# A state-space stage with softplus in squared factors, the skip term on TensorE and normalisations on ScalarE

### What is the reference?

```python
xn = (x - mu) / sqrt(var + LN_EPS) * ln_gamma + ln_beta
xb, z = split(xn @ W_in.T)                 # 256 channels each
xc = silu(conv_b + causal_conv(xb, conv_w))  # 4 taps
ssm_p = xc @ W_x.T                         # 1 + 16 + 16 columns
dt_raw, Bp, Cp = ssm_p[..., :1], ssm_p[..., 1:17], ssm_p[..., 17:]
dt = softplus(dt_raw @ w_dt.T + b_dt)
h  = exp(dt * A) * h + (dt * xc) * Bp      # scan over 256 steps, 16 states per channel
y  = sum_n(h * Cp) + D_param * xc
x1 = layernorm(x + (x + y * silu(z)) @ W_out.T)   # as used further on, cut
```

### What does the change do?

Softplus: the degree-8 polynomial is written as the product of four factors (k u + m)^2 + q; ScalarE makes the squares from the exponential, and VectorE has four operations in place of nine. The skip term D * xc becomes a diagonal matrix (`diag_d`) multiplied into the state sum by TensorE. Two normalisations move to ScalarE as scale and bias, for which GpSimd also makes a shift; the statistics of the next sequence are taken ahead of unit 0. The bf16 parts take three operations on fewer partitions. Silu of the next sequence comes after the decays of unit 2 in place of before them.

```diff
+def log1p_quadratics():
+    c = log1p_coefficients()
+    k = float(c[-1]) ** (1 / 8)
+    pairs = [z for z in np.polynomial.polynomial.polyroots(c) if z.imag > 0]
...
+    return k, [(-k * float(z.real), (k * float(z.imag)) ** 2) for z in pairs]
...
@@ gpsimd @@
+            def affine(k):
+                nln[0] += 1
+                pool.wait_ge(var_ready, nln[0])
+                pool.tensor_scalar(nmean[:, k, :], mv[:, k, :, 0], -1.0, None, ALU.mult)
+                link(pool.tensor_scalar(rstd[:, k, :], mv[:, k, :, 1], EPS, None, ALU.add))
+                link(pool.tensor_tensor(rstd[:, k, :], rstd[:, k, :], half[:, :], ALU.pow))
+                pool.sem_inc(rstd_ready, 1)
+                pool.tensor_tensor(shift[:, k, :], nmean[:, k, :], rstd[:, k, :], ALU.mult).then_inc(affine_ready, 1)
...
@@ scalar @@
+            def normalise(k, dst, src):
+                naff[0] += 1
+                act.wait_ge(affine_ready, naff[0])
+                for r in range(R):
+                    ins = A(dst[:, r, :], src[:, r, :], ACT.Identity, scale=rstd[:, k, r:r + 1], bias=shift[:, k, r:r + 1])
+                return ins
...
-                A(sp_a, sp_a, ACT.Exp, scale=-1.0).then_inc(sp_ready, 1)
+                link(A(sp_a, sp_a, ACT.Exp, scale=-1.0))
+                act.sem_inc(sp_ready, 1)
+                for i, sq in enumerate(squares):
+                    A(sq, sp_a, ACT.Square, scale=SQK, bias=centre[:, i:i + 1]).then_inc(squared, 1)
...
+            for c in range(CH):
+                A(diag_d[:, c, :], ident[:, :], ACT.Copy, scale=col("d_param", c))
...
                 decays(b, 0)
+                if b + 1 < B:
+                    normalise(0, xn, xs_[:, b + 1]).then_inc(xn_ready, 1)
                 decays(b, 1)
+                if b >= 1:
+                    normalise(1, xs_[:, b - 1], xs_[:, b - 1]).then_inc(x1_ready, 1)
...
+                decays(b, 2)
                 if b + 1 < B:
                     silus(b + 1)
-                decays(b, 2)
-                if b + 1 < B:
                     softplus(b + 1)
                 decays(b, 3)
...
@@ tensor, state_sum @@
+                if u == 0:
+                    for c in range(CH):
+                        mm(M[:, c, 0:T], diag_d[:, c, :], xc[:, b % 2, c, :], start=True, stop=False)
...
@@ vector @@
-                link(TTN(bc_r[:, :], TT[0:96, 1, 0:T], p_, ALU.subtract))
-                link(nc.vector.tensor_copy(bc_m[:, :], bc_r[:, :]))
-                link(TTN(bc_r[:, :], bc_r[:, :], bc_m[:, :], ALU.subtract), False)
-                link(nc.vector.tensor_copy(p_[32:64, :], bc_m[32:64, :]))
-                nc.vector.tensor_copy(p_[64:96, :], bc_r[64:96, :]).then_inc(parts_ready, 1)
+                link(TTN(bc_r[0:64, :], TT[0:64, 1, 0:T], p_[0:64, :], ALU.subtract))
+                link(nc.vector.tensor_copy(p_[0:64, :], bc_r[0:64, :]))
+                TTN(p_[0:32, :], bc_r[0:32, :], p_[0:32, :], ALU.subtract).then_inc(parts_ready, 1)
...
-                link(TS(sp_q, sp_a, C1[-1], None, ALU.mult))
-                for c_ in C1[-2::-1]:
-                    link(STT(out=sp_q, in0=sp_q, scalar=c_, in1=sp_a, op0=ALU.add, op1=ALU.mult))
-                link(TTN(dt_[:, b % 2], sp_q, sp_p, ALU.add))
+                for i, sq in enumerate(squares):
+                    dve.wait_ge(squared, 4 * b + i + 1)
+                    link(STT(out=sq_0, in0=sq, scalar=SQ[i][1], in1=sq_0 if i else sp_a, op0=ALU.add, op1=ALU.mult))
+                link(TTN(dt_[:, b % 2], sq_0, sp_p, ALU.add))
...
-                for c in range(CH):
-                    link(STT(out=yv[:, c, :], in0=xc[:, b % 2, c, :], scalar=col("d_param", c), in1=M[:, c, 0:T],
-                             op0=ALU.mult, op1=ALU.add), c == CH - 1)
-                link(TTN(yv, yv, sz[:, b % 2], ALU.mult))
+                link(TTN(yv, M[:, :, 0:T], sz[:, b % 2], ALU.mult))
...
             for b in range(B):
+                if b + 1 < B:
+                    variance(0, xs_[:, b + 1])
+                    nln[0] += 1
                 unit(b, 0)
                 if b >= 1:
                     residual(b - 1)
-                if b + 1 < B:
-                    variance(0, xs_[:, b + 1])
-                if b >= 1:
-                    residual_done(b - 1)
-                if b + 1 < B:
-                    normed(b + 1)
+                    nln[0] += 1
                 unit(b, 1)
```

More of the change, by code:

```diff
@@ L46, in log1p_coefficients @@
     u = (np.cos(np.pi * (np.arange(n) + 0.5) / n) + 1) / 2
-    return [float(v) for v in np.polynomial.polynomial.polyfit(u, np.log1p(u) / u, 8)]
+    return np.polynomial.polynomial.polyfit(u, np.log1p(u) / u, 8)
+def log1p_quadratics():
+    c = log1p_coefficients()
+    k = float(c[-1]) ** (1 / 8)
+    pairs = [z for z in np.polynomial.polynomial.polyroots(c) if z.imag > 0]
+    pairs.sort(key=lambda z: abs(z))
+    assert len(pairs) == 4 and c[-1] > 0
+    return k, [(-k * float(z.real), (k * float(z.imag)) ** 2) for z in pairs]
 def column_layout():
@@ L135, in build @@
         shared = sb("shared", [P, 2 * FT * T])
-        sp_a, sp_p, sp_q = (shared[:, i * CH * T:(i + 1) * CH * T].rearrange("p (c t) -> p c t", c=CH) for i in range(3))
+        sp_a, sp_p, sq_3, sq_0 = (shared[:, i * CH * T:(i + 1) * CH * T].rearrange("p (c t) -> p c t", c=CH) for i in range(4))
         gT = shared[:, 1024:1024 + FT * T].rearrange("p (f t) -> p f t", f=FT)
@@ L161, in build @@
         bc_r = early[0:96, T:2 * T]
-        bc_m = early[0:96, 2 * T:2 * T + T // 2].bitcast(BF16)
         junk = early[:, :].bitcast(BF16)[:, 0:G]
@@ L179, in build @@
         wkb = avg[:, 0:NH * DV]
+        sq_1, sq_2 = (avg[:, 400 + i * CH * T:400 + (i + 1) * CH * T].rearrange("p (c t) -> p c t", c=CH) for i in range(2))
+        squares = (sq_0, sq_1, sq_2, sq_3)
+        diag_d = V[:, KC * CH:KC * CH + CH, :]
         cand = sb("cand", [P, 2, NSEG, 8])
@@ L224, in build @@
         phase = sb("phase", [P, 2])
+        centre = sb("centre", [P, 4])
+        nmean = sb("nmean", [P, 2, R])
+        shift = sb("shift", [P, 2, R])
         S = ctx.enter_context(nc.psum_tensor("S", [P, 4 * 512], F32))
@@ L255, in build @@
         sz_ready = sem("sz_ready"); ssm_ps = sem("ssm_ps"); bc_hi = sem("bc_hi"); sp_ready = sem("sp_ready")
+        squared = sem("squared"); affine_ready = sem("affine_ready")
         parts_ready = sem("parts_ready"); dt_ready = sem("dt_ready"); abar_ready = sem("abar_ready")
@@ L278, in build @@
         block = ctx.enter_context(nc.Block())
-        C1 = log1p_coefficients()
+        SQK, SQ = log1p_quadratics()
         MAGIC = 1.5 * 2.0 ** 23
@@ L378, in layernorm @@
                 pool.tensor_tensor(rstd[:, k, :], rstd[:, k, :], half[:, :], ALU.pow).then_inc(rstd_ready, 1)
+            def affine(k):
[6 more added lines that the diff above has]
+                pool.tensor_tensor(shift[:, k, :], nmean[:, k, :], rstd[:, k, :], ALU.mult).then_inc(affine_ready, 1)
             link(pool.memset(half[:, :], -0.5))
             layernorm(0)
+            for i in range(4):
+                link(pool.memset(centre[:, i:i + 1], SQ[i][0]))
             link(pool.memset(phase[:, 0:1], float(np.pi / 2)))
@@ L424, in _ @@
             link(next(w_less)())
+            affine(0)
             gap(0, w_less, 2)
-            layernorm(0)
             gap(1, u_less, 4)
@@ L436, in _ @@
             u_all = quarters(u_ph, u_ph, u_exp, ALU.mult)
+            affine(0)
             gap(4, w_all, 2)
-            layernorm(1)
-            layernorm(0)
+            affine(1)
             gap(5, w_all, 2)
@@ L461, in penalty @@
                 pool.wait_ge(rstd_ready, nln[0])
+                pool.wait_ge(affine_ready, 2 * (B - 1))
                 if b >= 2:
@@ L512, in link @@
                 act.wait_ge(act_step, n[0])
+            naff = [0]
+            def normalise(k, dst, src):
[4 more added lines that the diff above has]
+                return ins
             def normed(b):
@@ L567, in _ @@
             silus(0)
+            act.wait_ge(consts_set, 1)
             softplus(0)
             act.wait_ge(ld_ident, 32)
+            for c in range(CH):
+                A(diag_d[:, c, :], ident[:, :], ACT.Copy, scale=col("d_param", c))
             A(sel[:, :], sel_c[:, :], ACT.Copy).then_inc(params_ready, 1)
@@ L575, in _ @@
                 ins.then_inc(s4_fun, 1)
-            act.wait_ge(consts_set, 1)
             for b in range(B):
                 decays(b, 0)
+                if b + 1 < B:
+                    normalise(0, xn, xs_[:, b + 1]).then_inc(xn_ready, 1)
                 decays(b, 1)
+                if b >= 1:
+                    normalise(1, xs_[:, b - 1], xs_[:, b - 1]).then_inc(x1_ready, 1)
                 if b + 1 < B:
@@ L794, in state_sum @@
                     for j in range(UN):
-                        ins = mm(M[:, c, 0:T], ident[:, :], hst[:, u % 2, c, j, :], start=(u + j == 0),
```

(1 more changed line is left out.)

### What does the profiler show before the change?

How to read it: one execution, slowest core, us unless ns; L and a number is a source line. 1 busy time by engine, 2 the same in 40 slices (tenths; PEclk the granted TensorE clock), 3 DMA queues, 4 the chain that set the end, 5 groups by cost and what they waited for, 6 DMA issues and landing times.

```text
span 764.3 us, 8538 instructions
## 1 busy us (share of the span) xinstructions
PE 510.2 (67%) x2610; PEld 383.1 (50%) x2610; DVE 603.5 (79%) x1965; ACT 403.7 (53%) x662; POOL 146.1 (19%) x143
## 2 busy tenths in 40 slices
PE   2246458446766874584776879857978827695596
PEld 1134336335555542252553667734756726575386
DVE  3989999989988698798969898789897787654322
ACT  1729534236133253667457597477688473940152
POOL 0432013323010000231303313124013024100100
PEclk9758658779789996667697989998989968899689
DMA  7100000000007000000100000100000000000000
GB/s 251 51 0 1 0 0 1 0 0 1 0 4 258 0 1 1 0 1 1 32 2 0 1 0 1 41 0 1 2 0 1 8 0 1 1 1 8 0 1 7
DMA packets 6749, 13.07 MB, mean 17 GB/s; under 512 B 2237, under 2 KB 5418, under 8 KB 6314
## 3 DMA queue, kind: packets, MB, share of 16 engines
q1 hardware_dynamic: 6698, 12.48, 5.1%
HBM read 11.81 MB, written 0.52 MB: 16 GB/s over the span
## 4 chain that ended last, share of the span: by engine, by line
DVE 48%; PE 25%; ACT 12%; issue 9%; POOL 3%; DMA 1%; SPq 1%; DVEq 1%; POOLq 0%; ACTq 0%
DVE cand L1313 6%; PE M L1024 6%; DVE big L1389 6%; PE TT L1013 6%; DVE big L1125 5%; DVE big L1131 4%; DVE big L1118 4%; PE M L936 3%; DVE shared L1105 3%; DVE cand L1328 2%; ACT att L647 2%; PE S L862 2%; ACT big L617 2%; DVE top L1332 2%; POOL rstd L378 2%
## 5 line engine op out<-in xcount | busy, mean ns | idle before, releaser
L862 PE MATMUL S<-ctxT,QT 97*128 97x512 f32 (+1 forms) x256 | 113.4, 592 | 43.6 <-ACT big L617 32.5
L1313 DVE MAX8 cand<-big 128x8 f32<-128x57 f32 (+1 forms) x896 | 126.4, 202 | 1.2 <-ACT big L617 1.2
L862 PEld LDWEIGHTS S<-ctxT,QT 97*128 97x128 f32 x256 | 53.3, 218 | 105.3 <-issue 62.2
L785 PE MATMUL S<-early,sel 96*128 96x256 bf16 x128 | 25.7, 340 | 90.0 <-DVEq L1133 61.5
L547 ACT ACTIVATE big<-big,a_neg 128x255 f32<-128x255 f32 x128 | 52.1, 494 | 49.6 <-DVEq L1107 49.6
L795 PE MATMUL M<-big,ident 128*128 128x256 f32 x256 | 75.9, 463 | 3.1 <-DVE big L1131 3.1
L1013 PE MATMUL TT<-x2T,moe_w 128*128 128x256 f32 x256 | 70.4, 424 | 10.6 <-ACT shared L683 10.2
L1125 DVE TENSOR_TENSOR_SCAN big<-big 128x1024 f32<-128x1024 f32 x32 | 71.7, 2283 | 3.4 <-ACT big L547 1.2
L683 ACT ACTIVATE shared<-TT,cols 128x256 f32<-128x256 f32 x128 | 52.2, 472 | 35.3 <-PE TT L1013 34.9
L1024 PE MATMUL M<-moe_w,shared 128*128 128x128 f32 x512 | 64.1, 283 | 9.2 <-DVEq L1490 8.5
L1389 DVE SCALAR_TENSOR_TENSOR big<-big,top,att 128x1601 f32<-128x1601 f32 x32 | 58.9, 1883 | 13.1 <-ACT att L647 11.8
(11 more groups left out here) (254 smaller groups left out, 942.7 us busy)
## 6 DMA issues: line engine op xcount, KB each, us to landing
moe_w<-in_moe_w SPq DMA_DIRECT2D x2, 2048.0 KB
ctxT<-in_ctxT SPq DMA_DIRECT2D x4, 600.4 KB
wts<-in_wts SPq DMA_DIRECT2D x1, 1444.0 KB, 8.1
dft<-in_dft SPq DMA_DIRECT2D x1, 768.0 KB, 10.4
rows<-in_rows SPq DMA_DIRECT2D x1, 644.5 KB, 10.4
xs_<-in_x SPq DMA_DIRECT2D x1, 512.0 KB, 4.4
V<-in_conv SPq DMA_DIRECT2D x1, 512.0 KB, 8.9
idft<-in_idft SPq DMA_DIRECT2D x1, 512.0 KB, 11.7
```

The costliest lines, as they stand in the source:

```text
L862: mm(S[:, 512 * q:512 * q + w], QT[:, k, r * P:(r + 1) * P], ctxT[:, b % 2, 512 * q:512 * q + w], start=True, stop=True).then_inc(s_ps, 1)
L1313: link(nc.vector.max(cand[:, g % 2, q, :], s[:, t % 2, k, q * SEG:end]), q == NSEG - 1)
```

### How long did it take before?

| | before |
|---|---|
| median of 3 runs | 765.28 us (764.5 to 765.97) |
| profiled execution | 766.29 us, span 764.3 us |
| VectorE (DVE) busy | 603.5 us, 79% |
| TensorE (PE) busy | 510.2 us, 67% |
| ScalarE (ACT) busy | 403.7 us, 53% |
| GpSimd (POOL) busy | 146.1 us, 19% |
| 40 to 125 us: DVE, ACT busy | 78.86, 43.04 us of 85 |
| 125 to 205 us: DVE, ACT busy | 75.19, 30.32 us of 80 |
| 205 to 285 us: DVE, ACT busy | 68.66, 30.21 us of 80 |

### What did the forecast say?

The prediction took VectorE's queue to bound the state-space stage unless another engine ends last. Its terms, 3.5 + 6.6 + 9.2 - 6 = 13.3 us off 765.3, gave 752 us, range 745 to 759.

### Did it help?

Change in run time: -1.3%.

| | before | after |
|---|---|---|
| median | 765.62 us | 756.74 us |
| ratio, 95% interval | | 0.9871 (0.9833 to 0.9909) |
| profiled execution, span | 766.29, 764.28 us | 757.84, 755.96 us |
| start of the first MAX8 of the attention | 263.88 us | 250.61 us |
| from there to the end | 500.39 us | 505.34 us |

The kernel is faster by 1.3%. Three executions of it took 752.79, 755.64 and 757.84 us; a fourth, of 1031.27 us, was a disturbed one and stands in the median but not in the ratio. Timed again beside the experiments it took 756.13 us against 766.69, a ratio of 0.9845 (0.9817 to 0.9872).

What follows compares the result with a forecast made beforehand.

Steps and rivals of the forecast that it cites:

- the largest term of the forecast: State-space stage: normalisations leave VectorE together with the wait for GpSimd, gaining 2.3 us in each of four sequences, 9.2 us.
- The shorter polynomial: Softplus on VectorE: eight chained operations of 5.78 us become four taking 2.9; the first polynomial gives about 3.5 us.
- the three later ends: Sequence ends: gating waits for TensorE's state sum until near 155.1 instead of 156.49; 2.2 us gained each, 6.6 in three.
- ScalarE's added work: State-space stage: table load of 1.28 us and four squares at 0.6 us each precede the bf16 copy; 6 us lost.
- waits for the bf16 copy: Two middle sequences: copy some 4 us later, VectorE stands for it; three short operations instead of five return 0.7 to 2.
- The stage's sum of 13.3 us: State-space stage, ending with the first attention scores: 3.5 + 6.6 + 9.2 - 6 = 13.3 us gained.
- the last end: End of the last sequence: the last gating gains nothing, since the scores wait for the state sum.
- The last step: Whole kernel: the stage's 13.3 us come off the total of 765.3 us, giving 752 us.

### Why was the prediction right in the time and wrong in several of its terms?

The main cause of the gain is the work that left VectorE at softplus and in the three small parts around it (the skip term, the bf16 parts, the place of Silu), and not the normalisations, the largest term of the forecast. With the normalisations put back on VectorE the changed kernel took 754.62 us against 766.0 before, a ratio of 0.9855 (0.9831 to 0.9879), and its first attention MAX8 came at 250.54 us; with the whole change the ratio was 0.9845 (0.9817 to 0.9872) and the first MAX8 at 250.61 us, against 263.88 before. The forecast was 752 us with 745 to 759; 756.74 lies inside, but the gain was some 9 us and not 13.3, and in the sum of the stage wrong terms made up for each other: that the time came out is in part luck.

How much of it is softplus is shown by the traces to within a few microseconds. Put alone into the old kernel, it brought the first MAX8 4.2 us forward; taken alone out of the changed kernel, it put the first MAX8 5.6 us back (256.24 us). The medians disagree with each other: 757.28 us for softplus alone, against 766.69, but 761.63 for everything except softplus, against 766.0. Three of the four executions of the first kernel had a granted clock of 0.839 to 0.842 (754.61 to 758.28 us) and one 0.827 (762.95); of the second, three of eight had 0.836 to 0.842 (754.03 to 759.13) and five 0.825 to 0.827 (761.42 to 762.99). So the two medians also differ by how often the higher clock came, and they do not show that softplus alone gives the whole gain.

The shorter polynomial was forecast at 3.5 us for the first sequence and 6.6 us for the three later ends, where the gating would come to wait for TensorE's state sum. The traces have 3.25 us at the first unit and 6.6 us at the three ends together (57.17 us before, 50.53 after, with 0.75 us of statistics moved into each), and the gating does wait for the state sum, 7.8 us in all over the four ends. This mechanism was right. The single ends gave 1.2, 2.3 and 3.1 us, with state sums of 6.07, 5.04 and 4.78 us, so that the sum of 6.6 met the forecast exactly is luck.

The normalisations were forecast to bring 9.2 us, because they leave VectorE's queue together with a wait for GpSimd. This step failed. They do leave it: from unit 0 to unit 1 the four sequences together need 41.10 us instead of 53.44, some 2 us of this only because statistics moved ahead of unit 0. But 10.4 us are lost from unit 1 to unit 2 (58.31 us instead of 47.94). In the middle sequences the spread of B for unit 2 comes behind the next sequence's transposes, convolution and gate projection in TensorE's queue, and VectorE stands 2.84 and 2.32 us for it; in the first sequence it stands 2.93 us for ScalarE's functions of the S4D part, in the last 2.74 us for the DMA that rearranges the S4D kernel, and 1.5 us for spread and decays. In the old kernel these had come in time, behind a VectorE that was normalising. With the normalisations put back on VectorE the wait for the spread of unit 2 was gone, and the kernel was no slower than with the whole change (754.62 us); the normalisations alone, in the old kernel, gave 0.9971 (0.9945 to 0.9998), and 3.2 us at the first MAX8.

ScalarE's added work was forecast to cost 6 us net, most of it as waits for the bf16 copy, which would come some 4 us later in two sequences. This term was sized wrongly. The table load of 1.28 us and the four squares (0.7 us each) stand ahead of the copy as forecast and delay it by 4 us (6.60 us from the first operation of softplus to the copy instead of 2.64), but VectorE waited only 2.53 us twice. The wait of 0.30 us, to which the 4 us were added, stood where TensorE's state sum ahead of softplus's input had taken 5.14 us; it took 3.62 us in the old kernel's next sequence, without such a wait, and in both of the kernel after. The wait at unit 2 does not account for it: with the normalisations back on VectorE, where unit 2 no longer waits, VectorE stood 2.6 us twice for the copy just the same. The three shorter operations, 1.1 us in place of 3.4 and 1.9, paid for the rest: unit 2 to unit 3 took 47.80 us in sum against 47.53. The number of table loads did not grow, two in each middle sequence as before: the one that stood ahead of the decays now stands ahead of the exponential. The Trainium skill, "ScalarE: Activation LUTs", section "Table sets: the hidden batching unit", says that cheap functions lie in every set and that calls are to be batched by set. The trace agrees: the absolute value and the relu of softplus ran behind Silu without a load, and the load came at the exponential.

The stage's sum of 13.3 us nevertheless came out (263.88 to 250.61 us for the first MAX8, 13.27): 3.25 us at the first unit, 12.3 from unit 0 to 1, minus 10.4 from 1 to 2, minus 0.3 from 2 to 3, and 8.3 at the four ends. The 10.4 us were not foreseen; 6 us foreseen as lost were not. At the last end, where nothing was forecast, 1.7 us came from the last state sum, 3.69 us long instead of 5.38, at a granted clock of 1.00 instead of 0.68. It took 3.69 us in every profiled kernel with the normalisations on ScalarE and 5.38 or 6.66 us in the others, which no term of the forecast had.

The last step, that what the stage gains reaches the end, failed too, by 4.95 us: from the first MAX8 to the end the kernel after took 505.34 us instead of 500.39, with the operations of that stretch unchanged. In its first 100 us TensorE was granted half clock for 51.8 us, and it fell on work that others waited for: the 26 matmuls of the first mean took 5.91 us instead of 3.17, and the lead over the old kernel fell from 13.8 to 10.6 us there. The old kernel was slow at the second mean (5.82 us), where the changed one was slow again (5.29), and 2.3 us more went some 160 us behind the first MAX8. With idle matmuls after the first ten score steps the granted clock of those 100 us rose from 0.74 to 0.88, the 26 matmuls of the first mean took 3.17 us, the stretch 499.98 us, and the kernel 750.92 us. So the loss is TensorE's half clock, at 1.2 of 2.4 GHz, in the profiled executions. It is where the half clock falls that counts, and not how much of it there is: with softplus alone the granted clock of the 100 us was 0.70, against 0.77 in the old kernel, the first mean took 5.59 us and the second 3.17, and the stretch was 501.5 us. Why it falls as it does is open. The stretch was 504.2 to 505.4 us in the profiled kernels with the normalisations on ScalarE (without the idle matmuls) and 500.4 to 501.5 in the others, so that move may have a part in it; but where the other two of these lost most of it was over 400 us behind the first MAX8, and timed executions of one program spread over 4 to 9 us. The Trainium skill, "TensorE: Matmul & The Clock Gate", section "HAM oscillation — how this bites in real kernels", has the clock drop again between matmul bursts that are parted by waits. The idle matmuls, which filled part of the waits and raised the granted clock, agree with it.

The skip term as a matmul, the shorter bf16 parts and the place of Silu were not run one by one. In the traces the three together brought the first MAX8 forward by 9.2 us when they joined softplus (259.69 to 250.54 us) and by 4.4 us when they joined the normalisations (260.65 to 256.24). In the medians, joined to softplus, they brought nothing (0.9855 and 0.9857). The parts of the change do not add up, and what each of the three is worth stays open.

### What carries over to other kernels?

Before counting work that leaves the busiest engine as gained, follow its queue to the next thing that it takes from another engine, and ask how early that can be there: here VectorE came 12.3 us earlier to unit 1, over four sequences, and 10.4 of them were lost at unit 2, where TensorE, ScalarE and a DMA came last. Of the work taken out of the polynomial, some 3.5 us in each of four sequences, 4.2 to 5.6 us reached the end of the stage. Where executions of one kernel spread more than the effect, compare the traces at a fixed point of the program, here the first MAX8, beside the medians. A gain of one stage is also to be looked for at the end: a stage of unchanged code can take back several microseconds when TensorE's clock falls on other work.

### What did the runs show of the hardware?

A TensorE that does more can make a kernel shorter: 80 idle matmuls in the first ten score steps raised its busy time in 100 us from 63.22 to 74.89 us and its granted clock from 0.74 to 0.88, and the time fell by 5 us.

VectorE's bf16 parts took longer beside GpSimd: in the old kernel with the normalisations alone moved, the 96x256 copy to bf16 took 1.29 us in the second sequence, while four GpSimd operations of 5.11 us in all ran, and 0.29 us in the first, where none ran. The Trainium skill, "SBUF — State Buffer", section "SBUF: two separate sides", has the two engines share a port pair that one holds for a whole instruction. These two durations agree with it.

Two profiled executions of the changed kernel agreed within 0.15 us at every start of a unit, with TensorE at half clock for the same 51.8 us of 100, while its executions lay between 752.79 and 757.9 us. One kernel's executions can also fall into two groups: everything but softplus took 761.42 to 762.99 us five times, at a granted clock of 0.825 to 0.827, and 754.03 to 759.13 us three times, at 0.836 to 0.842.
